# Other places for the small operations of an attention, a norm moved into its tail, and a bias added by VectorE

## What was changed

- Layer 0's bias is loaded into all partitions, and VectorE adds it to the product in PSUM, once per batch; the four bias matmuls per batch are gone.
- The small operations of the attention stand at other offsets, several of VectorE's are cut in halves or quarters in successive half-steps, and the copies out of `misc` come mostly one half-step later (`LATE`).
- Layer 3's norm, transposes and logits of batches 0 to 6 and the eight squarings are hung at half-steps from `TAIL` (240) on, at which VectorE has no row maxima left. Their copies are made by VectorE in place of ScalarE. Batch 7's stay behind the attention. The last output projection waits for the squarings.
- The tiles for this lie in XE, which the attention uses before for its own temporaries and cosines, and in ST. GpSimd makes the fills.

```diff
-    bo = sb("bo", [1, D], c=ph0)
+    bo = sb("bo", [P, D], c=ph0)
...
-    S.dma_start(bo[:], a["l0_bo"]).then_inc(*w0_sem.one(16))
+    S.dma_start(bo[:], a["l0_bo"].to_broadcast([P, D])).then_inc(*w0_sem.one(16))
...
                 own = bank[b][:, q * D:(q + 1) * D]
-                mm(own, HT[:, q * P:(q + 1) * P, b], M["l0_wo"][:], stop=False)
-                last = mm(own, rk("ones")[0:1, :], bo[:], start=False)
+                last = mm(own, HT[:, q * P:(q + 1) * P, b], M["l0_wo"][:])
...
         def finish(b):
             sg = sg0[b % 4][:]
+            V.wait_ge(s0_m, b + 1)
+            tt(tokens(bank[b][:]), tokens(bank[b][:]), bo[:].unsqueeze(1).to_broadcast([P, NQ, D]), ALU.add
+               ).then_inc(sx0, 1)
             V.wait_ge(silu0, b + 1)
-            V.wait_ge(s0_m, b + 1)
+            V.wait_ge(sx0, 2 * b + 1)
             tt(sg, sg, tokens(bank[b][:]), ALU.mult).then_inc(sx0, 1)
-            V.wait_ge(sx0, b + 1)
+            V.wait_ge(sx0, 2 * b + 2)
             tt(x_tiles(b), x_tiles(b), sg, ALU.add).then_inc(x0_done, 1)
...
+    XE = sb("XE", [P, NTT, D + 2])
+    pw_last = sb("pw_last", [P, 2, P])
+    w6 = {"st": ST[:, 3, 0:2 * NQ * 6].rearrange("p (k q s) -> p k q s", k=2, q=NQ),
+          "mv": ST[:, 3, 64:64 + 2 * NTT].rearrange("p (i s) -> p i s", s=2),
+          "rstd": ST[:, 3, 128:128 + 2 * NTT].rearrange("p (k i) -> p k i", k=2)}
+    pwT = [ST[:, 4 + k // 2, k % 2 * 256:k % 2 * 256 + 256].rearrange("p (m n) -> p m n", m=2) for k in range(8)]
+    pwT.append(pw_last[:])
+    cur = ST[:, 0:2, :].rearrange("p s (m c n) -> p s m c n", m=2, c=2)
+    xe_flat = XE[:].rearrange("p i d -> p (i d)")
...
-    cosq = sb("cosq", [P, 2, T], c=ph2)
-    cosk = sb("cosk", [P, 2, T], c=ph2)
-    wl = working(ph2, "l2", ("q1", "q2", "k1", "k2", "od", "rb", "ao"), 1)[0]
+    cosq, cosk = (xe_flat[:, k:k + 2 * T].rearrange("p (c n) -> p c n", c=2) for k in (4 * T, 6 * T))
+    wl = working(ph2, "l2", ("od", "rb", "ao"), 1)[0]
+    wl |= {n: xe_flat[:, k * T:(k + 1) * T] for k, n in enumerate(("q1", "q2", "k1", "k2"))}
...
-    H0, H1 = -LEAD - 38, NH + LEAD + 20
-    OFF = {"xnT": -22, "q": -21, "qs": -19, "k": -17, "ks": -14, "lg": -12, "v": -6, "gT": -1, "m0": 9, "m1": 17,
-           "f0": 21, "f1": 23, "m2": 25, "f2": 27, "f3": 29, "m3": 33, "wo": LEAD + 50}
-    LATE = ("q", "qs", "k", "ks", "f0", "f1", "f2", "f3")
+    H0, H1 = -LEAD - 56, NH + LEAD + 24
+    OFF = {"xnT": -22, "q": -20, "qs": -18, "k": -15, "ks": -13, "lg": -11, "gT": 0, "v": 6, "m0": 8, "m1": 16,
+           "f0": 22, "m2": 24, "f1": 26, "f2": 28, "f3": 30, "m3": 34, "wo": LEAD + 51}
+    LATE = tuple(n for n in OFF if n not in ("m1", "lg"))
...
+    TAIL, LATER = NH - LEAD + 1, NB - 1
+
+    def tail_at(h, off, n=LATER):
+        b, rest = divmod(h - TAIL - off, 2)
+        return b if rest == 0 and 0 <= b < n else None
...
+    ROUTE_AT = (-10, -9, -8, -8, -7, -6, -6, -5, -5, -3)
...
+    def turned3(b, dst):
+        PE.wait_ge(xn6, b + 1)
+        if b >= 2:
+            PE.wait_ge(xf6, b - 1)
+        turned(dst, lambda q: XE[:, b * NQ + q, 0:D]).then_inc(xnT6, 1)
+
+    def logits3(b):
+        PE.wait_ge(xf6, b + 1)
+        for q in range(NQ):
+            i = b * NQ + q
+            last = mm(bank[2][:, i * NE:(i + 1) * NE], XNT[:, b, q * P:(q + 1) * P], M["l3_rw"][:])
+        last.then_inc(lg6, 1)
+
+    def stats3(b):
+        V.wait_ge(x2_done, 2 * b + 2)
+        V.wait_ge(*misc_taken("f3", NB - 1))
+        for q in range(NQ):
+            last = V.bn_stats(w6["st"][:, b % 2, q, :], X[:, b * NQ + q, :])
+        last.then_inc(*dve6.one("stats"))
+        V.wait_ge(*dve6.at("stats", b))
+        for q in range(NQ):
+            last = V.bn_aggr(w6["mv"][:, b * NQ + q, :], w6["st"][:, b % 2, q, :])
+        last.then_inc(*dve6.one("aggr"))
+
+    def normed3(b):
+        V.wait_ge(*pool6.at("rstd", b))
+        for q in range(NQ):
+            i = b * NQ + q
+            last = ts(XE[:, i, 0:D], X[:, i, :], w6["mv"][:, i, 0:1], w6["rstd"][:, 1, i:i + 1],
+                      ALU.subtract, ALU.mult)
+        last.then_inc(xn6, 1)
+
+    def xf3(b):
+        V.wait_ge(xnT6, b + 1)
+        V.wait_ge(gated2, NQ * (b + 1))
+        V.tensor_copy(XNT[:, b, :], bank[b % 2][:]).then_inc(xf6, 1)
+
+    def rstd3(b):
+        own = slice(b * NQ, b * NQ + NQ)
+        G.wait_ge(*dve6.at("aggr", b))
+        G.tensor_scalar(w6["rstd"][:, 0, own], w6["mv"][:, own, 1], LN_EPS, None, ALU.add).then_inc(*pool6.one("var"))
+        G.wait_ge(*pool6.at("var", b))
+        G.tensor_tensor(w6["rstd"][:, 1, own], w6["rstd"][:, 0, own], expo[:], ALU.pow).then_inc(*pool6.one("rstd"))
 
...
+            if (b := tail_at(h, 3)) is not None:
+                PE.wait_ge(mx_sem, TILES * NB)
+                turned3(b, bank[b % 2])
+            if (b := tail_at(h, 5)) is not None:
+                logits3(b)
+            if (k := tail_at(h, 10, 8)) is not None:
+                PE.wait_ge(*misc_taken("m3", NB - 1))
+                PE.wait_ge(pwc6, k + 1)
+                for m in range(2):
+                    c = cur[:, k % 2, m]
+                    mm(misc[:, m * 256:m * 256 + P], c[:, 1, :], c[:, 0, :])
+                    last = mm(misc[:, m * 256 + P:m * 256 + 256], c[:, 0, :], c[:, 1, :])
+                last.then_inc(pw6, 1)
...
             if (b := misc_at(h, "wo")) is not None:
                 PE.wait_ge(ao_sem, b + 1)
+                if b == NB - 1:
+                    PE.wait_ge(pwc6, 9)
...
-            if (b := batch_at(h, 31)) is not None:
+            if (b := batch_at(h, 32)) is not None:
                 A.wait_ge(*misc_taken("f3", b))
                 if b >= 2:
-                    A.wait_ge(x2_done, b - 1)
+                    A.wait_ge(x2_done, 2 * (b - 1))
                 A.activation(th[b % 2][:], gt[:], ACT.Tanh, scale=0.5).then_inc(th_sem, 1)
...
-            if (b := batch_at(h, -38)) is not None:
-                bn_stats(wl, b).then_inc(*dve3.one("stats"))
-            if (b := batch_at(h, -37)) is not None:
-                V.wait_ge(*dve3.at("stats", b))
+            for half in range(2):
+                if (b := batch_at(h, half - 56)) is not None:
+                    for q in (2 * half, 2 * half + 1):
+                        last = V.bn_stats(wl["st"][:, q, :], X[:, b * NQ + q, :])
+                    last.then_inc(*dve3.one(f"stats{half}"))
+            if (b := batch_at(h, -54)) is not None:
+                V.wait_ge(*dve3.at("stats1", b))
                 bn_aggr(wl).then_inc(*dve3.one("aggr"))
-            if (b := batch_at(h, -35)) is not None:
-                V.wait_ge(*pool3.at("rstd", b))
-                normed(wl, b).then_inc(*dve3.one("xn"))
+            for q in range(NQ):
+                if (b := batch_at(h, q - 34)) is not None:
+                    V.wait_ge(*pool3.at("rstd", b))
+                    ts(wl["xn"][:, q, :], X[:, b * NQ + q, :], wl["mv"][:, q, 0:1], wl["rstd"][:, 1, q:q + 1],
+                       ALU.subtract, ALU.mult).then_inc(xn_sem, 1)
...
-                if (b := batch_at(h, -11 + i // 2)) is not None:
+                if (b := batch_at(h, ROUTE_AT[i])) is not None:
...
-            if (b := batch_at(h, 33)) is not None:
-                V.wait_ge(th_sem, b + 1)
-                stt(th[b % 2][:], th[b % 2][:], 1.0, gt[:], ALU.add, ALU.mult).then_inc(a_sem, 1)
+            for half in range(2):
+                if (b := batch_at(h, 34 + half)) is not None:
+                    V.wait_ge(th_sem, b + 1)
+                    own = th[b % 2][:, 2 * half:2 * half + 2, :]
+                    stt(own, own, 1.0, gt[:, 2 * half:2 * half + 2, :], ALU.add, ALU.mult).then_inc(a_sem, 1)
             if (b := misc_at(h, "wo")) is not None:
-                V.wait_ge(a_sem, b + 1)
+                V.wait_ge(a_sem, 2 * b + 2)
                 stt(th[b % 2][:], tokens(misc[:]), 0.5, th[b % 2][:], ALU.mult, ALU.mult).then_inc(taken, 1)
-                V.wait_ge(*misc_taken("wo", b))
-                tt(x_tiles(b), x_tiles(b), th[b % 2][:], ALU.add).then_inc(x2_done, 1)
-            if (b := batch_at(h, LEAD + 41)) is not None:
+            for half in range(2):
+                if (b := batch_at(h, LEAD + 53 + half)) is not None:
+                    V.wait_ge(*misc_taken("wo", b))
+                    own = X[:, b * NQ + 2 * half:b * NQ + 2 * half + 2, :]
+                    tt(own, own, th[b % 2][:, 2 * half:2 * half + 2, :], ALU.add).then_inc(x2_done, 1)
+            if (b := batch_at(h, LEAD + 43)) is not None:
                 V.wait_ge(den_in, 16 * (b + 1))
                 if b >= 2:
                     V.wait_ge(rec_out, 16 * (b - 1))
                 V.reciprocal(rc[:, 1, :], rc[:, 0, :]).then_inc(rec_sem, 1)
+            if (b := tail_at(h, 0)) is not None:
+                stats3(b)
+            if (b := tail_at(h, 2)) is not None:
+                if b == 0:
+                    V.wait_ge(*pool3.at("ks", NB - 1))
```

(124 more changed lines are left out.)

64 lines of the change are left out of this document (19 added, 45 removed).

## The program it belongs to

```
layer 0: s = tanh recurrence over the tokens, state 128, then h @ Wo.T + bo;  f = 8 experts, top 2, 128 -> 512 -> 128
layer 1: s = linear recurrence, state 32;                                   f = one expert of 8 per batch
layer 2: s = attention, 16 heads of 8, 4 key and value heads, rotary;       f = 8 experts of 128 -> 128, top 2, all computed
layer 3: s = two gated state-space mixers and convolutions;                 f = 8 experts, top 2, 128 -> 512 -> 128, scales
```

## The kernel as it stood

| what | us |
|---|---|
| time of one execution, median of 3 (1622.46 to 1627.6) | 1627.15 |
| the profiled execution's own time / its span | 1617.6 / 1616.3 |
| busy: TensorE matmuls / VectorE / ScalarE / GpSimd | 1207.5 / 915.1 / 736.2 / 494.7 |
| end of layer 0, time from one batch's product to the next (366.97 to 372.94) | 6.0 |
| attention's row maxima, first and last start | 515.3, 1008.0 |
| pair of half-steps after the last score tile, at first (1016.46 to 1019.16, 1015.18 to 1017.89) | 2.7 |
| the same later (1023.32 to 1027.48) | 4.16 |
| two transposed score tiles, four value products, at first | 0.50, 1.07 |
| the same later | 0.80, 1.94 |
| output projection of one batch, four 128x128x128 matmuls, at 1012.67 | 1.16 |
| denominators: issue of the store, start of the last reciprocal | 1040.59, 1047.90 |
| layer 3's norm: one batch on VectorE, statistics and aggregate / normalizing | 0.86 + 0.38 / 1.1 |
| from the first aggregate's end to the normalizing (the root, on GpSimd; 1066.76 to 1068.33) | 1.6 |
| from one batch's normalizing to the next (1070.56 to 1072.75) | 2.2 |
| fills ahead of the norm (1059.94 to 1065.48) | 5.5 |

### Its profile

How to read it: one execution, slowest core, us unless ns; L and a number is a source line. 1 busy time by engine, 2 the same in 40 slices (tenths; PEclk the granted TensorE clock), 3 DMA queues, 4 the chain that set the end, 5 groups by cost and what they waited for, 6 DMA issues and landing times.

```text
span 1616.3 us, 22222 instructions
## 1 busy us (share of the span) xinstructions
PE 1207.5 (75%) x6242; PEld 658.0 (41%) x6242; DVE 915.1 (57%) x2500; ACT 736.2 (46%) x1911; POOL 494.7 (31%) x469
## 2 busy tenths in 40 slices
PE   5201999996964888888789788655669989888980
PEld 3100777764332334234244243151225555545550
DVE  5642777745464687787787777066434243534214
ACT  4442666642210275666666667422123453443444
POOL 1275344402104323433433431025731111111120
PEclk7555999955785598789999899676579999999995
DMA  9411122130103222332333331000110000000005
GB/s 329 141 53 49 55 57 59 52 111 1 52 26 85 47 93 37 106 90 62 104 91 62 100 95 44 9 9 33 52 38 26 25 24 27 27 25 27 22 22 158
DMA packets 74069, 102.07 MB, mean 63 GB/s; under 512 B 15353, under 2 KB 52770, under 8 KB 73506
## 3 DMA queue, kind: packets, MB, share of 16 engines
q1 hardware_dynamic: 63602, 80.08, 18.1%
q0 software_dynamic: 9344, 20.07, 3.7%
q10 hardware_dynamic: 1008, 0.51, 0.1%
HBM read 71.25 MB, written 30.29 MB: 63 GB/s over the span
## 4 chain that ended last, share of the span: by engine, by line
PE 61%; DVE 14%; POOL 9%; issue 7%; ACT 5%; DMA 3%; SPq 1%; ACTq 0%; DVEq 0%; POOLq 0%
PE bank L101 55%; DVE qmax L1134 5%; PE bank L195 5%; POOL x_scr L1760 4%; POOL x_scr L659 4%; DVE ub L98 1%; DMA yk<-y_scr 1%; DVE X L92 1%; ACT ex L1080 1%; PE bank L1660 1%; DVE q_l L92 1%; DVE hT L634 1%; ACT xT L1704 1%; DVE XE L95 1%; ACT ST L530 1%
## 5 line engine op out<-in xcount | busy, mean ns | idle before, releaser
L1134 DVE TENSOR_REDUCE qmax<-bank 128x1 f32<-128x512 f32 x512 | 328.7, 684 | 106.8 <-PE bank L101 101.5
L1080 ACT ACTIVATE ex<-bank 128x512 f32<-128x512 f32 x512 | 277.7, 594 | 177.7 <-PE bank L101 176.7
L101 PE MATMUL bank<-QS,KS 32*128 32x512 f32 x512 | 140.1, 538 | 62.3 <-DVE qmax L1134 52.1
L98 DVE SCALAR_TENSOR_TENSOR ub<-ST,decay,BXT 128x8 f32<-128x8 f32 x511 | 115.0, 225 | 97.8 <-ACT ST L530 79.0
L1765 POOL DMA_INDIRECT y_scr<-yb,di x72 | 70.3, 976 | 317.9 <-ACT yb L1722 313.3
L530 ACT ACTIVATE ST<-ub 128x8 f32<-128x8 f32 x512 | 106.0, 207 | 125.3 <-DVE ub L98 105.7
L101 PE MATMUL bank<-KS,QS 24*128 24x512 f32 x512 | 149.3, 551 | 15.3 <-DVE qmax L1134 9.8
L101 PE MATMUL bank<-ex,VA 128*32 128x512 f32 x1024 | 154.9, 681 | 0.0
L101 PEld LDWEIGHTS bank<-QS,KS 32*128 32x128 f32 x512 | 54.4, 198 | 202.5 <-ACT ex L1080 192.0
L92 DVE TENSOR_TENSOR vy<-ge,bank 128x512 f32<-128x512 f32 x72 | 49.5, 687 | 141.6 <-PE bank L101 125.4
L664 POOL DMA_INDIRECT y_scr<-yb,di x72 | 68.8, 956 | 112.3 <-ACT yb L561 110.0
(11 more groups left out here) (299 smaller groups left out, 2209.8 us busy)
## 6 DMA issues: line engine op xcount, KB each, us to landing
ST<-gate_d SPq DMA_DIRECT2D x32, 512.0 KB, 5.6
x_scr<-in_fill SPq DMA_DIRECT2D x2, 4680.0 KB, 18.7
xb<-x_scr SPq DMA_DIRECT2D x144, 65.0 KB
yk<-y_scr SPq DMA_DIRECT2D x16, 512.0 KB, 4.0
QS<-qhl SPq DMA_DIRECT2D x96, 64.0 KB
w<-in_l_w SPq DMA_DIRECT2D x16, 256.0 KB, 4.5
scb<-in_l_s SPq DMA_DIRECT2D x16, 256.0 KB, 5.7
y_scr<-yb,di POOLq DMA_INDIRECT x144
```

What stands on the lines that cost most here:

```text
L98: return V.scalar_tensor_tensor(out=o, in0=x, scalar=s, in1=y, op0=op0, op1=op1)
L101: return PE.matmul(o, l, r, start=start, stop=stop)
L1080: A.activation(ex[:, n % 8, :], se_bank[n % 3][:], ACT.Exp, scale=SM_SCALE).then_inc(ex_sem, 1)
L1134: V.tensor_reduce(qmax[:, b % 2, r, 4 * g + q:4 * g + q + 1], sc_bank[j % 3][:], AX_X, ALU.max).then_inc(mx_sem, 1)
```

## A guess before measuring

TensorE was taken to set the pace at layer 0's end, then VectorE without bias matmuls; the attention's tail had VectorE nearly empty but not TensorE. 10 + 21 + 9 - 7 - 4 = 29 us off 1627 gave 1598 us, range 1577 to 1615.

## On the chip

The edit cost 2.6% of the run time.

The changed kernel took 1670.56 us (median of four runs, 1663.52 to 1673.96) where the kernel before took 1627.38 us (1622.46 to 1629.03): the ratio is 1.0265, with a 95% interval of 1.0224 to 1.0306. It is 43 us slower. The profiled execution took 1671.94 us, its span is 1670.6 us.

A forecast was written before the change was run, and what follows sets the result against it.

The forecast's parts named there:

- The main part of the attention: Attention's main part, VectorE idle 101.5 us for TensorE over 512 reductions: bursts spread, work stays, 9 us gained.
- End of layer 0: End of layer 0: without bias matmuls VectorE sets the pace, 3.3 us a batch, ending near 364: 10 us gained.
- Layer 3's norm behind the attention: Between last update of X and layer 3's sort: 29.7 us shrink to 9 with one batch left, 21 us less.
- The tail: Attention's last 17 half-steps: added TensorE work loses 7 us; squarings before the last reciprocal lose 4 us more.
- The strongest way to the other side: Tail's TensorE stays half speed, late squarings hold reciprocal 7 us, waits lengthen 1 us per batch: 1636 us; slower chance 0.04.

## Review

### Why the prediction was wrong

The forecast was 1598 us, 29 less than before; the change took 43 more, 1670.6 us. That is also beyond the 1636 us that the forecast named as the strongest case against itself. It was a sum of five terms, and one of them carries more than the whole error: 85 us, where the forecast and the measurement are 73 apart.

The attention is a pipeline of half-steps. In each, TensorE makes two score tiles, of which VectorE takes the row maxima, and two transposed score tiles, of which ScalarE takes the exponentials; in every second one it also makes the value products. The main part is the stretch from the first to the last row maximum, the tail what follows it up to the last addition to X.

**The main part of the attention: forecast 9 us gained, measured 76.2 lost.** The forecast read the idle time in front of the row maxima (101.5 us for TensorE), and argued that spreading the small operations takes bursts away while the amount of work stays. That last half of the sentence was the failing step: the amount per batch stays, but not the amount per half-step, and the forecast never wrote down which half-steps already hold the value products. The offsets in the diff say it. Before, the projections of q and k, the expert groups and the output projection had mostly odd offsets, which fall into the other half-steps. The change gives nearly all places even offsets: one half-step in two has value products, an expert group and score tiles, and the next only score tiles.

The kernel before, timeline of all engines (start, us, instruction, idle before and its releaser), a pair of half-steps with an expert group:

```profile
822.94 1.08 ACT L1080 ACTIVATE ex<-bank 128x512 f32<-128x512 f32 x2 [1.35 <-PE bank L101]
...
823.03 1.06 PE L101 MATMUL bank<-ex,VA 128*32 128x512 f32 x8
...
824.03 0.50 PE L101 MATMUL bank<-QS,KS 32*128 32x512 f32 x2
...
824.46 2.05 PE L101 MATMUL bank<-l_w,ST 128*128 128x128 f32 x16
...
827.00 1.09 ACT L1080 ACTIVATE ex<-bank 128x512 f32<-128x512 f32 x2 [1.35 <-PE bank L101]
```

The value products (823.03) stand between the score tiles of one half-step and the next (824.03), and the expert group (824.46) behind those. From one pair's exponentials to the next are 4.06 us, and the waits in front of them are 1.35 us.

The changed kernel, the same view, such a pair of half-steps:

```profile
841.58 1.08 ACT L1163 ACTIVATE ex<-bank 128x512 f32<-128x512 f32 x2 [2.58 <-PE bank L101]
841.65 1.29 DVE L1217 TENSOR_REDUCE qmax<-bank 128x1 f32<-128x512 f32 x2 [2.06 <-PE bank L101]
...
842.49 0.50 PE L101 MATMUL bank<-QS,KS 32*128 32x512 f32 x2 [0.94 <-DVE qmax L1217]
...
843.16 1.26 DVE L1217 TENSOR_REDUCE qmax<-bank 128x1 f32<-128x512 f32 x2
...
843.29 1.06 PE L101 MATMUL bank<-ex,VA 128*32 128x512 f32 x8 [0.29 <-ACT O L1171]
...
844.29 2.05 PE L101 MATMUL bank<-l_w,ST 128*128 128x128 f32 x16
...
847.02 0.60 ACT L1163 ACTIVATE ex<-bank 128x512 f32<-128x512 f32 x1 [2.72 <-PE bank L101]
847.09 0.69 DVE L1217 TENSOR_REDUCE qmax<-bank 128x1 f32<-128x512 f32 x1 [2.22 <-PE bank L101]
```

The score tiles (842.49) wait 0.94 us for VectorE, which still takes the maxima of the ones before from the banks that the new ones need (the transposed tiles stand behind the same wait): in the light half-step TensorE could run ahead, and has nowhere to put its product. Then value products (843.29) and the expert group (844.29) follow each other, 1.06 and 2.05 us; ScalarE waits 2.72 and VectorE 2.22 us for the next scores. The pair takes 5.44 us (841.58 to 847.02) with the same instructions. The work is not more; it can't be shared between a full half-step and an empty one, because, as I read the 0.94 us, only three banks of scores stand between the engines.

With every place one half-step later and nothing else changed, the kernel took 1595.5 us (0.983 of the kernel before) against 1670.6 (1.027 of it), and the main part 497.1 us against 568.8. That is the main cause of the measured outcome: 71.7 us of the main part, more than the 43 us by which the change is slower, hang on which of two neighbouring half-steps hold the small matmuls. Its timeline, the same view:

```profile
858.17 1.09 ACT L1163 ACTIVATE ex<-bank 128x512 f32<-128x512 f32 x2 [0.90 <-PE bank L101]
...
858.27 1.06 PE L101 MATMUL bank<-ex,VA 128*32 128x512 f32 x8
...
859.26 0.50 PE L101 MATMUL bank<-QS,KS 32*128 32x512 f32 x2
...
859.70 2.05 PE L101 MATMUL bank<-l_w,ST 128*128 128x128 f32 x16
...
862.24 1.09 ACT L1163 ACTIVATE ex<-bank 128x512 f32<-128x512 f32 x2 [1.36 <-PE bank L101]
```

The value products (858.27) and the expert group (859.70) are separated again by score tiles, and the pair takes 4.07 us. The traces bear this out for all batches. The ten half-steps from a batch's first expert group on, which hold its four groups, took, by the starts of their exponentials and summed over eight batches, 165.8 us before, 203.6 in the changed kernel and 159.7 with the shift: 43.9 of the 71.7 us. With the additions to X moved they took 199.2 us, and 161.0 with the shift as well, 38.2 of 53.9. Some 7 of the other 28 us are additions that waited less; the rest, the other places and the clock, is not separated. No run shifted the places by two half-steps, which would keep the clash and move them all the same.

**A second cost in the same part: additions to X that wait for GpSimd.** The additions of the new X, which read two inputs in SBUF, were one operation of 0.69 us per batch, and in the batch looked at it ended just before GpSimd's product (777.02 and 777.29 us). Cut in halves and moved by three half-steps, they meet them. The changed kernel, the same view, around 797 us (the last two rows are for the last section):

```profile
797.06 2.35 POOL L1357 TENSOR_TENSOR ST<-ST,XNT 128x1024 f32<-128x1024 f32 x1
797.09 2.60 DVE L92 TENSOR_TENSOR X<-X,th 128x256 f32<-128x256 f32 x1
...
800.44 0.79 PE L101 MATMUL bank<-QS,KS 32*128 32x512 f32 x2 [1.20 <-DVE qmax L1217]
...
800.45 0.79 PE L101 MATMUL bank<-KS,QS 24*128 24x512 f32 x2
```

The half (VectorE, 128 x 256) starts 0.03 us after GpSimd's product of two SBUF tiles, and takes 2.60 us; the same half takes 0.41 us where GpSimd is still. It ends 0.28 us after GpSimd's instruction (799.69 and 799.41), and the row maxima behind it on VectorE come late. The Trainium skill, page "SBUF — State Buffer", section "Who interferes with whom", says that a VectorE instruction with two inputs in SBUF and a GpSimd instruction that reads SBUF contend for a pair of ports that only one of them has at a time; the trace agrees, with 0.41 against 2.60 us. The twelve halves of six batches take 17 us more than they should. Moved to half-steps in which none of them waits (twelve halves in 5.0 us), the additions made the main part 41.1 us shorter in the changed kernel, and 23.3 us in the one with the shift. That the effect is larger than 17 us fits what else moved, the granted clock from 0.84 to 0.91 and TensorE's busy time from 441.6 to 408.8 us; that the stalls are what lowers the clock is argued from this, not shown alone.

**The gain that was forecast.** With the shift and the moved additions together the kernel took 1575.5 us, ratio 0.970 to before, and its main part 473.8 us: 18.8 us below before, where the forecast said 9. So a gain is there in a kernel in which the two costs are absent. That it comes from spread bursts, as the forecast argued, is not shown: 11.5 of the 18.8 us are less busy time of TensorE with as many matmuls (401.9 and 413.4 us, at a granted clock of 0.92 and 0.88), the additions stand elsewhere than in the change, and with the shift alone the main part was 4.5 us longer than before, not 9 shorter.

**End of layer 0: forecast 10, measured 15.6.** The mechanism was right: without the bias matmuls VectorE sets the pace, 3.2 us a batch (3.3 forecast), and it ended at 364.7 us (forecast 364). The size was off because the old end was taken one batch too early, at 374.4 us, when the last update of X ended at 380.3. About 4 us more were gained between there and the first row maximum, which I did not trace to an instruction.

**Layer 3's norm behind the attention: forecast 21, measured 20.4.** From the last addition to X to the sort took 10.0 us, where it took 30.4.

**The tail: forecast 7 and 4 lost, measured 19.3.** The 7 were 18 us of added matmuls, less 4 that would fit into gaps and 7 that a higher clock would give back. From the last row maximum to the last copy of attention outputs, the kernel before and after (length of the stretch, busy times and numbers of TensorE's matmuls and weight loads, VectorE, ScalarE and GpSimd, granted clock, DMA share, GB/s):

```profile
1008.00:1040.00 32.00, 26.56 (x123) 7.35 (x123) 2.76 (x5) 20.50 (x40) 0.00 (x0) 0.68 0.00 1
1064.60:1113.70 49.10, 44.56 (x233) 25.06 (x234) 27.51 (x108) 20.42 (x41) 10.34 (x15) 0.69 0.01 2
```

TensorE's busy time grew by the 18.0 us of the forecast, and the stretch by 17.1. The two deductions failed. Its idle time fell by 0.9 us, not 4 (5.4 to 4.5). And the granted clock stayed where it was, 0.68 and 0.69: it rose to the higher level from 1101 us on, but had been at the lower one for 28 us before that, where it was for 21 us in the kernel before. The logits, estimated at 0.7 us, took 0.96 to 1.06 at the higher level and 1.71 at the lower, but the four transposes, priced at 1.16 and 2.05, took 0.66 and 1.12, so the two errors nearly cancelled, which is luck. The wait of the last reciprocal behind the stretch grew by 2.6 us (7.9 to 10.5), where 4 was forecast.

**The strongest way to the other side** that the forecast named, 1636 us, had the right sign for the tail, whose clock did not rise on the whole, and gave 1 us in each batch of the main part to some wait in the new places. The measured loss there was 9.5 us a batch (76.2 over eight).

**What stays open.** With all places of the attention put back, and the rest of the change kept, the kernel took 1608.2 us, and its main part 507.7 us, 15.1 more than before with the same order of matmuls. TensorE's busy time in it is 15.7 us longer for the same 2811 matmuls (429.1 and 413.4 us, at a granted clock of 0.84 and 0.88), so the loss is matmuls at the lower level. The largest piece is in the last batch (63.6 us at 0.73 instead of 54.2 at 0.94), but why the clock was lower is not shown. The price of the later copies out of the bank `misc`, through which all small matmuls pass, was not measured alone; they also stand in the kernel whose main part is 473.8 us, so they do not by themselves make it longer than before.

### What to carry to other kernels

Before moving work in a software pipeline, write down for each step what each engine has to do in it, and look for what recurs with the same period: here a shift of one half-step was worth 54 to 72 us, and the sum of the work said nothing of it. When a VectorE operation that reads two tiles in SBUF is moved or cut in pieces, look up what GpSimd does at the new time: here a piece of 0.41 us that met it took 2.60. And a change of one parity or lead may move more than it seems to, so make the experiment that shifts one group against the other before the one that changes a shared constant.

### What the runs showed of the hardware

Score products on different row groups of TensorE ran at the same time here, and those on the same did not. The plain score tiles use 24 rows and the transposed ones 32; the group is the tile's number modulo four, and the plain tile's number is ahead by twice the lead, two tiles of each being made in a half-step. With a lead of 17 (half-steps between a plain tile and its transposed one) the numbers differ by 34, two modulo four, and all four tiles stand in different groups; in the changed kernel the timeline has the two pairs start 0.01 us apart and take 0.79 us each at the lower clock (the rows at 800.44 and 800.45 us above). With a lead of 18 they differ by 36, and the pairs stand in the same two groups. Timeline of that kernel:

```profile
730.94 0.79 PE L101 MATMUL bank<-QS,KS 32*128 32x512 f32 x2 [0.56 <-DVE qmax L1217]
...
731.51 0.66 PE L101 MATMUL bank<-KS,QS 24*128 24x512 f32 x2
```

The second starts 0.57 us after the first, in place of 0.01. With that lead the changed kernel took 1.062 times the kernel before (1721.3 us) instead of 1.027 (1670.6), and the kernel before 1.121 times its own time at 17 (1821.4 against 1625.7 us on the same chip); I had expected no such effect. How much of this is the serial tiles is not isolated, since the lead also moves the small matmuls against the value products. The Trainium skill, page "TensorEngine Tiling (Array Packing)", section "Key Properties", says that different tiles of the array can load weights and multiply in parallel; the trace agrees, with 0.01 against 0.57 us. In the changed kernel the granted clock of the main part also fell, from 0.84 to 0.72, while TensorE was busy for more of it (557 of 627 us, where it was 442 of 569). Part of that busy time is the lower clock's own doing, and what in the stream lowered it these runs do not tell.
